# Two native key blocks, one image's statistics on two engines, and a few moves in the order of events

## What was changed

- The first two key blocks of image 1 (s = 16 and 17) are computed by native f32 products, like those of image 0, instead of three products of split parts. Their splits (`key_high` on ScalarE, `key_low` on VectorE) are gone.
- The odd blocks of image 2's statistics go from ScalarE (two passes over 1024 columns) to VectorE (two `bn_stats` over 512 columns); a longer sequence of small operations combines both halves. In the first three blocks of image 1 the odd one is taken after the first link of the chain.
- `add_cov` is parted from `cov`: outside the first three blocks of an image it comes after the running maximum of the next block.
- The third link of a block is put ahead of the last events of the third convolution unit, instead of behind them.
- The load of the ring (`load`) moves from the end of a block to just behind the block's last transposes.

```diff
+FIRST_PARTED = BLOCKS + 2
...
     if q == 1 and b < 4:
-        at = (2 * b, 2 * b + 1)
+        at = (2 * b,) if b < LAG else (2 * b, 2 * b + 1)
...
-        out += [("key_high", BLOCKS), ("key_low", BLOCKS)] if b == 14 else [("key_high", BLOCKS + 1), ("key_low", BLOCKS + 1)] if b == 15 else []
...
         if chained:
             chain(3 * b)
+            out += [("stat", 2, 2 * b + 1), ("load_stat", BLOCKS + 2 * b + 3)] if q == 1 else []
...
-        out += moment_events(q, b)
-        out += [("second", p)] if b == 0 else []
+        sums = [("add_cov", *at) for at in moment_events(q, b)] + ([("second", p)] if b == 0 else [])
+        out += [("cov", *at) for at in moment_events(q, b)]
+        out += sums if chained else []
         if composes:
             out.extend(compose_events(p, (3, 4, 5)))
-        out += [("turn", s, 1)]
+        out += [("turn", s, 1), ("load", s + RING)]
         if chained:
             chain(3 * b + 1)
         out += [("max", s + 1)] if s + 1 < ALL_BLOCKS else []
+        out += [] if chained else sums
...
-        work(2)
+        beside = unit_events(first_unit + 2) if first_unit >= 0 else []
+        out += beside[:2]
         if chained:
             chain(3 * b + 2)
-        out.append(("load", s + RING))
+        out += beside[2:]
         out += stat_events(q, b)
...
-                    if s < BLOCKS:
+                    if s < FIRST_PARTED:
                         last = pe.matmul(key_ps[:, half], wk_now[:, :], x_ring[:, s % RING, half], start=True, stop=True)
                     else:
                         last = three(key_ps[:, half], wk_hi[:, :], wk_lo[:, :], key_hi[:, half], key_lo[:, half], True, True)
...
                     elif what == "stat":
-                        if at[0] > 1:
+                        if at[0] > 2 or at[0] == 2 and at[1] % 2 == 0:
                             statistics(*at)
...
                     elif what == "stat":
-                        if at[0] == 1:
+                        if at[0] == 1 or at[0] == 2 and at[1] % 2:
                             statistics(*at)
```

More of the change, by code:

```diff
@@ L132, in moment_events @@
         return []
-    return [(what, q, n) for n, group in enumerate(groups_of(q)) if group[-1] == b - 1 for what in ("cov", "add_cov")]
+    return [(q, n) for n, group in enumerate(groups_of(q)) if group[-1] == b - 1]
 def compose_events(p, units):
@@ L165, in first_step_events @@
         out += [] if b < HEAD_BLOCKS else [("split_high", b)]
-        out += moment_events(0, b) if b else []
+        for at in moment_events(0, b) if b else []:
+            out += [("cov", *at), ("add_cov", *at)]
         out += [("prepare", b - 1)] if 1 <= b < 6 else []
@@ L188, in step_events @@
         units = iter(range(UNITS_PER_BLOCK * (q * BLOCKS - BLOCKS - LAG), UNITS * ALL_TILES))
-        out += moment_events(q, 0) + [("second", p)]
+        for at in moment_events(q, 0):
+            out += [("cov", *at), ("add_cov", *at), ("second", p)]
         for n in range(CHAIN):
@@ L334, in build @@
         x_sums = sb("x_sums", [CH, 2, BLOCKS])
+        odd_moments = sb("odd_moments", [CH, 2])
+        odd_mean = sb("odd_mean", [CH, 1])
+        odd_square = sb("odd_square", [CH, 1])
+        twice = sb("twice", [CH, 2])
         totals = sb("totals", [CH, 2])
@@ L389, in build @@
         stat_done = [sem(f"stat_done{n}") for n in range(2)]
+        shared_ready = sem("shared_ready")
         totals_ready = sem("totals_ready")
@@ L660, in key @@
                 pe.wait_ge(ring_loaded[s % RING], 16 * (s // RING + 1))
-                if s >= BLOCKS:
-                    pe.wait_ge(key_lo_ready, s - BLOCKS + 1)
+                if s >= FIRST_PARTED:
+                    pe.wait_ge(key_lo_ready, s - FIRST_PARTED + 1)
                 for h in range(2):
                     half = slice(h * HALF, (h + 1) * HALF)
-                    if s < BLOCKS:
+                    if s < FIRST_PARTED:
                         last = pe.matmul(key_ps[:, half], wk_now[:, :], x_ring[:, s % RING, half], start=True, stop=True)
@@ L893, in statistics @@
                 n = BLOCKS * (i - 1) + j
+                summed = n - BLOCKS + 1 - (BLOCKS // 2 if i > 2 else j // 2)
                 if j == 0:
@@ L898, in statistics @@
                                accum_out=x_sums[:, 0, j:j + 1]).then_inc(stat_summed, 1)
-                act.wait_ge(stat_summed, n - BLOCKS + 1)
+                act.wait_ge(stat_summed, summed)
                 act.activation(x_pair[:, n % 2, :], x_pair[:, n % 2, :], ACT.Square,
@@ L1010, in statistics @@
                 for h in range(2):
-                    n = 2 * j + h
+                    n = 2 * (j if i == 1 else j // 2) + h
                     ins = dve.bn_stats(x_stats[:, 6 * n:6 * n + 6], x_pair[:, j % 2, h * HALF:(h + 1) * HALF])
@@ L1019, in pivot, with shared_moments @@
                 dve.tensor_scalar(neg_pivot[:, :], pivot_sum[:, :], -1.0 / HALF, None, ALU.mult).then_inc(pivot_ready, 1)
+            def shared_moments():
+                for n in range(2):
+                    dve.wait_ge(stat_done[n], BLOCKS)
+                dve.reduce_sum(totals[:, :], x_sums[:, :, 0:BLOCKS:2], axis=mybir.AxisListType.X)
+                then(shared_ready, 1, dve.bn_aggr(odd_moments[:, :], x_stats[:, 0:6 * BLOCKS]))
+                then(shared_ready, 2, dve.tensor_tensor(odd_mean[:, :], odd_moments[:, 0:1], neg_pivot[:, :], ALU.add))
+                dve.scalar_tensor_tensor(out=twice[:, 0:1], in0=totals[:, 0:1], scalar=2.0 / PIXELS, in1=odd_mean[:, :],
+                                         op0=ALU.mult, op1=ALU.add)
+                then(shared_ready, 3,
+                     dve.scalar_tensor_tensor(out=odd_square[:, :], in0=odd_mean[:, :], scalar=odd_mean[:, 0:1], in1=odd_moments[:, 1:2],
+                                              op0=ALU.mult, op1=ALU.add))
+                then(shared_ready, 4,
+                     dve.scalar_tensor_tensor(out=twice[:, 1:2], in0=totals[:, 1:2], scalar=2.0 / PIXELS, in1=odd_square[:, :],
+                                              op0=ALU.mult, op1=ALU.add))
+                then(shared_ready, 5, dve.tensor_scalar(averages[:, :], twice[:, :], 0.5, None, ALU.mult))
+                dve.scalar_tensor_tensor(out=moments[:, 1:2], in0=averages[:, 0:1], scalar=averages[:, 0:1],
+                                         in1=averages[:, 1:2], op0=ALU.mult, op1=ALU.subtract)
+                then(moments_ready, 3, dve.tensor_tensor(moments[:, 0:1], averages[:, 0:1], neg_pivot[:, :], ALU.subtract))
             def take_moments(i):
+                if i == 2:
+                    shared_moments()
+                    return
                 if i < 2:
@@ L1030, in take_moments @@
                     dve.wait_ge(stat_done[n], BLOCKS // 2 * i)
-                then(totals_ready, i - 1, dve.reduce_sum(totals[:, :], x_sums[:, :, :], axis=mybir.AxisListType.X))
-                then(averages_ready, i - 1, dve.tensor_scalar(averages[:, :], totals[:, :], 1.0 / PIXELS, None, ALU.mult))
+                then(totals_ready, i - 2, dve.reduce_sum(totals[:, :], x_sums[:, :, :], axis=mybir.AxisListType.X))
+                then(averages_ready, i - 2, dve.tensor_scalar(averages[:, :], totals[:, :], 1.0 / PIXELS, None, ALU.mult))
                 dve.scalar_tensor_tensor(out=moments[:, 1:2], in0=averages[:, 0:1], scalar=averages[:, 0:1],
@@ L1087, in key_low @@
             def key_low(s):
-                dve.wait_ge(key_hi_ready, s - BLOCKS + 1)
+                dve.wait_ge(key_hi_ready, s - FIRST_PARTED + 1)
                 dve.wait_ge(key_done, s)
```

## The program it belongs to

```python
# x: (8, 128, 128, 128) f32
def gn(v):       # 32 groups
    g = v.reshape(B, 32, C // 32, H, W)
    m, s = mean(g, (2, 3, 4)), var(g, (2, 3, 4))
    return ((g - m) / sqrt(s + 1e-5)).reshape(v.shape)

def attention(v):
    q, k, v = split(einsum('bchw,oc->bohw', v, w_qkv))   # 4 heads of 32
    k = softmax(k, axis=pixels)
    context = einsum('bhdn,bhen->bhde', k, v)
    return w_out @ einsum('bhde,bhdn->bhen', context, q) + b_out

x = x + attention(gn(x))
x = x + conv3x3(gn(x), weight)
```

## Where the time went without the edit

| | busy us | share of span |
|---|---|---|
| TensorE matmul (PE) | 1697.3 | 97% |
| VectorE (DVE) | 1502.7 | 86% |
| ScalarE (ACT) | 1276.9 | 73% |
| GpSimd (POOL) | 83.1 | 5% |
| Span of the profiled execution | 1746.6 | |
| Device time of the same execution | 1748.37 | |

### Profiler output for the unedited kernel

The page is one execution under the profiler, slowest core; times in us unless marked ns, Lnnn a source line. Parts: engine busy times, 40 slices in busy tenths (PEclk is TensorE's granted clock), DMA queues, the critical chain, the costliest instruction groups (busy, mean ns, idle before and its releaser), DMA issues.

```text
span 1746.6 us, 27585 instructions
## 1 busy us (share of the span) xinstructions
PE 1697.3 (97%) x9856; PEld 1439.3 (82%) x9856; DVE 1502.7 (86%) x2214; ACT 1276.9 (73%) x2056; POOL 83.1 (5%) x93
## 2 busy tenths in 40 slices
PE   7987999999999999999999999999999999999998
PEld 6776888888888888888888888888888888888665
DVE  6864698988989888998889989998898988988897
ACT  3666888878888788887888878887888657664332
POOL 1000000100001000000001000010000000000000
PEclk9997999999999999999999999999999999999999
DMA  7743376666667557666567647666566545555686
GB/s 299 250 120 112 97 247 217 201 200 186 224 208 247 170 202 226 194 208 214 191 207 244 207 165 247 196 207 216 162 214 219 175 139 184 175 162 154 180 234 168
DMA packets 68724, 343.62 MB, mean 197 GB/s; under 512 B 7664, under 2 KB 12016, under 8 KB 44272
## 3 DMA queue, kind: packets, MB, share of 16 engines
q1 hardware_dynamic: 58944, 275.60, 43.3%
q0 software_dynamic: 9072, 66.06, 18.9%
q10 hardware_dynamic: 576, 0.20, 0.0%
HBM read 207.62 MB, written 133.17 MB: 195 GB/s over the span
## 4 chain that ended last, share of the span: by engine, by line
PE 85%; DVE 10%; issue 3%; ACT 1%; DMA 1%; DVEq 0%; POOL 0%; ACTq 0%; POOLq 0%
PE conv_ps L600 13%; PE conv_ps L602 13%; PE conv_ps L601 13%; PE gram_ps L706 10%; PE gram_ps L730 7%; PE wide_ps L676 6%; PE wide_ps L683 6%; PE wide_ps L600 3%; PE wide_ps L602 3%; PE wide_ps L601 3%; PE conv_ps L648 2%; PE wide_ps L666 1%; PE gram_ps L735 1%; DVE win_lo L1226 1%; DVE x_parts L1084 1%
## 5 line engine op out<-in xcount | busy, mean ns | idle before, releaser
L600 PE MATMUL conv_ps<-win_hi,wc_hi 128*128 128x512 f32 x1104 | 465.8, 422 | 0.0
L602 PE MATMUL conv_ps<-win_hi,wc_lo 128*128 128x512 f32 x1104 | 441.7, 400 | 0.0
L601 PE MATMUL conv_ps<-win_lo,wc_hi 128*128 128x512 f32 x1104 | 441.4, 400 | 0.0
L873 ACT ACTIVATE xt<-wide_ps 128x512 f32<-128x512 f32 x256 | 151.9, 593 | 199.7 <-PE wide_ps L676 199.0
L706 PEld LDWEIGHTS gram_ps<-xt,et 128*128 128x128 f32 x2048 | 249.6, 192 | 12.7 <-issue 2.3
L706 PE MATMUL gram_ps<-xt,et 128*128 128x129 f32 x2048 | 252.4, 276 | 1.9 <-ACT et L876 1.5
L602 PEld LDWEIGHTS conv_ps<-win_hi,wc_lo 128*128 128x128 f32 x1104 | 209.0, 189 | 53.5
L600 PEld LDWEIGHTS conv_ps<-win_hi,wc_hi 128*128 128x128 f32 x1104 | 208.9, 189 | 42.5 <-issue 1.9
L601 PEld LDWEIGHTS conv_ps<-win_lo,wc_hi 128*128 128x128 f32 x1104 | 209.0, 189 | 42.1 <-issue 1.9
L1226 DVE TENSOR_TENSOR win_lo<-points,win_hi 128x1024 fp32r<-128x1024 f32 x184 | 224.9, 1222 | 10.4 <-ACT win_hi L907 10.4
L907 ACT ACTIVATE win_hi<-points 128x1024 fp32r<-128x1024 f32 x184 | 195.7, 1064 | 47.3 <-DVE points L1221 37.5
(11 more groups left out here) (177 smaller groups left out, 2603.4 us busy)
## 6 DMA issues: line engine op xcount, KB each, us to landing
x_ring<-in_x SPq DMA_DIRECT2D x128, 512.0 KB, 10.0
out<-far_sum SPq DMA_DIRECT2D x63, 1024.0 KB, 4.7
out<-stage POOLq DMA_DIRECT2D x63, 1024.0 KB, 11.8
x_pair<-in_x SPq DMA_DIRECT2D x114, 512.0 KB, 7.3
x_tile<-in_x SPq DMA_DIRECT2D x48, 1152.0 KB, 5.5
x_tile<-in_x SPq DMA_DIRECT2D x16, 1088.0 KB, 5.0
x_tile<-in_x SPq DMA_DIRECT2D x4, 512.0 KB, 12.2
points<-in_x SPq DMA_DIRECT2D x3, 512.0 KB, 9.6
```

What stands on the lines that cost most here:

```text
L600: pe.matmul(ps_out, w_hi, m_hi, start=start, stop=False)
L601: pe.matmul(ps_out, w_hi, m_lo, start=False, stop=False)
L602: return pe.matmul(ps_out, w_lo, m_hi, start=False, stop=stop)
L873: act.activation(xt[:, s % 2, SUB * h:SUB * (h + 1), 1:GRAM], xt_ps.rearrange("n (s c) -> n s c", c=CH), ACT.Identity).then_inc(xt_ready, 1)
```

## Measured

Change in run time: -1.3%.

The changed kernel takes 1725.89 us (median of four runs, 1722.14 to 1727.95) against 1747.40 us for the kernel before in runs beside it. The ratio is 0.9872, with a 95% interval of 0.9849 to 0.9895: 21.5 us less.

A forecast was written before the change was run, and what follows sets the result against it. The prediction took TensorE, busy for 97% of the span, to set the time. Gains of 3.3 + 6.9 + 1.5 + 8 = 19.7 us, less about 1 us for VectorE, gave 1730 us, range 1722 to 1739 us.

The forecast's parts named there:

- The two moves of sums and ring loads: Ring loads and later sums of moments: predicted to change nothing in stretches where TensorE is full.
- Time counts only where TensorE waits: Work taken off VectorE or ScalarE counts only at the border of images 0 and 1, and a little at later borders.
- Later borders: TensorE's waits for third (1.0 us) and sixth fold (0.7 us) covered; six borders make 10 us, 8 us taken.
- Native keys: First border: one ScalarE and VectorE split pair (1.05 + 1.24 us) goes, half of another counted; about 3.3 us.
- native keys cost TensorE only time in which it waits anyway: First border: native keys cost TensorE a little more, but in time in which it waits anyway; no size given.
- Statistics: First border: three blocks of image 2's statistics move from ScalarE's place on the chain to VectorE; 3 x 2.3 = 6.9 us.
- Clock: First border: TensorE's clock is down there, and a denser stretch may give back some 1 to 2 us; 1.5 summed.
- VectorE as the new limit in image 1: Image 1: VectorE, 93% busy, takes on eight blocks of statistics; about 1 us subtracted; as limit, 9.6 us lands on TensorE.
- 1756 us: Time if VectorE limits image 1 and delayed maxima eat the border gains; strongest way to slower, slower given chance 0.03.

## Afterwards

### Why the prediction was right, and which of its terms were not

The main cause of the 21.5 us is twofold, and each half is shown by a run. The first half lies at the six later borders, from one image to the next, where the chain of nine small products turns an image's sums into weights: TensorE computes a link, VectorE copies it (a fold), and TensorE waits for the copy. With the third link of a block alone put back behind the events of the third convolution unit the kernel took 1737.5 us, 11.6 us more than the changed kernel, and TensorE's waits for the third and sixth folds came back with 6.4 and 4.4 us. The second half lies at the first border, where image 0 ends and image 1 begins: with native keys and shared statistics both undone, and the link left in its new place, the kernel took 1737.7 us, 11.8 us more. The two halves sum to 23.4 us, a little above the 21.5 us measured at once; the intervals of the three ratios are 4 to 8 us wide. The two moves of sums and ring loads weigh nothing that can be measured (1728.1 us with both undone, with intervals that overlap), as predicted.

Point by point:

- *Time counts only where TensorE waits.* Right in the main: of the 20.4 us that the span lost, 17.1 us are idle time of TensorE and 3.3 us busy time. What the rule left out is time in which TensorE works slowly (see the clock below).
- *Later borders: both folds move ahead of long VectorE passes, 8 us of the 10 us of waits.* The mechanism was right, the size too careful: no other wait came up in place of the two, so all six borders gave their full 1.75 us, 10.5 us in waits and 11.7 us from the first weights of image 0 to those of image 6. It was enough that the two small folds stood ahead of one or two passes of 1.2 us. VectorE's order mattered, not its load: it is busier after the change (88% against 86%).
- *Native keys: the splits of two key blocks go, 3.3 us.* This term was too small. (One pair of splits and half of another, 2.29 + 1.15 us, is nearer 3.4.) The two waits of TensorE for the splits were 3.50 and 1.15 us, 4.65 us in all, and the prediction missed that these waits bring the clock down for the work behind them. Undone alone, the keys cost 5.4 us; in the trace the stretch from the last moments of image 0 to the first link goes from 18.53 us before to 10.94 us after the change. That the clock is a price of its own was shown, in single traces, by filling the 3.5 us wait with useless products: the keys came no earlier, but the stretch fell from 18.02 to 15.66 us. That native keys cost TensorE only time in which it waits anyway wasn't so, though it is small: a block's native keys take 1.72 us, against 1.42 us for the six parted products without a wait at full clock, in a stretch where TensorE is now busy for 10.92 of 10.94 us.
- *Statistics: three blocks leave ScalarE, 3 x 2.3 = 6.9 us.* This term failed. Each block moved to VectorE takes 2.3 us off ScalarE, but only the first reached TensorE in full: with the statistics alone put back the border grew by 2.75 us, 2.3 us of them in the first block of image 1, and the kernel's time was the same within its noise (1726.1 us). In the second block the changed kernel's TensorE ran at half clock (one gram product took 3.78 us, against 2.02 us at full clock in the run with the keys put back) and was itself as slow as ScalarE's longer list had been. With the clock full that stretch took 11.72 us with shared statistics and 13.47 us without; with the clock at half it took 13.57 us with them and 13.52 us without. The step that failed was to read three equal lines on the chain of waits as three equal savings, although the chain runs on through other engines as soon as one line goes.
- *Clock: 1 to 2 us, as a small bonus.* It is larger, and it ties the terms together. Keys and statistics undone one at a time lengthened the border by 4.8 and 2.75 us; undone together by 10.6 us (58.36 against 47.78 us), 3.1 us more than the sum. TensorE's busy and idle time over the border show where these 3.1 us lie. The keys alone added 7.2 us of idle time and took off 2.4 us of busy time, the statistics alone added 2.3 and 0.5 us; both together added 7.4 us of idle and 3.2 us of busy time. So the pair has 2.0 us less idle time than the sum and 5.1 us more busy time: the surplus is products that run slowly, not waits. The granted clock over the border agrees, 0.82 with both undone and 0.86 to 0.94 in the changed kernel and with one part undone. Each of these is one execution, and in which stretch the clock falls differs between executions of nearly the same border (third in the changed kernel, fourth with the two moves put back), with nearly the same sum, 47.8 and 47.5 us. Counted from the latter the surplus is 2.8 us, 2.6 us of it busy time.
- *VectorE as the new limit in image 1: 1 us in the sum, and 1756 us as the other side.* It did not become the limit. VectorE went from 89.2 to 93.7 of 100 us between 200 and 300 us, and TensorE stayed busy for all 100. Putting the statistics back shortened image 1 behind the border by 0.45 us, all that a cost of VectorE could be. (The 1756 us were not worked out in full: 9.6 us on top of the kernel before make 1758 us, and which 2 us of gains were kept isn't said.)

The keys were put too low by 2 to 4 us, the statistics too high by 4 us, the later borders too low by about 3.6 us. That the total of 1730 us came within about 4 us of the 1725.9 us measured is partly luck, because these errors partly cancel; so is it that keys, statistics and clock together, 11.7 us in the prediction, meet the 11.9 us by which the first border shrank.

On the clock the trace agrees with what the Trainium skill says, on the page TensorE: Matmul & The Clock Gate, in the section on the HAM clock gate: "the default state is throttled, and activity releases the throttle". With the keys alone put back, the four transposes that follow the late keys took 1.05 us, and the next four of the same kind, behind a gram product and with no wait in between, took 0.60 us. In the changed kernel the granted clock of the stretch with the slow gram product was 0.62, a mixture of the levels of 1.2 and 2.4 GHz.

### What to carry to other kernels

On an engine that is nearly full, look for small instructions that another engine waits for and that stand behind long ones nobody needs yet: moving one fold ahead of 2.3 us of VectorE's work gave as much as all the work removed at the first border. Where one engine's passes stand several times on the chain of waits, don't count each as saved: of three passes' 6.9 us here the border gave 2.75 us. Count the first, and hold the others open until a run has taken them away. And price a wait of TensorE with the slower products behind it, not only with its own length.

### What the runs showed of the hardware

- Useless products in a wait made the kernel's border shorter: with 3.5 us of idle TensorE ahead of the first six key products, all but the first took 0.63 us; with 2.75 us of the wait filled they took 0.39 to 0.40 us. With the same wait of 3.5 us in another run the second and third still took 0.39 us and the last two 0.63 us, so the loss behind an equal wait is not always the same.
- The same gram product of 16 instructions took 2.02 us at full clock and 3.78 us at half; but a slow product can be free. With the clock at half, TensorE's wait for the fold behind it was 1.16 us in the changed kernel, and 3.35 us in three runs where the product ran at full clock (granted clock of the stretch 0.94 to 1.00); the whole border took 47.8 us in the first case and 47.5 us in the two others that have the same keys and statistics.
- Executions of kernels that are equal there differ by a fall of the clock: the stretch between the first weights of images 6 and 7 took 188.60 us where the clock stayed full at the last border, and 191.08 us where the granted clock was 0.83 between 1600 and 1620 us. In all eight traces of this document it is 188.60 us in the two whose clock stayed full there, and 190.35 to 191.43 us in the six where the granted clock was 0.50 to 0.69 in the 5 us ahead of the first weights of image 7. A difference of 2 us between two single profiles of this kernel tells nothing by itself.
